# Attention in an 8-core transformer layer: transposed scores per head pair with the projections inside it, 128-row tiles dealt out in turn to the cores, one-pass norm

## What was changed

Attention is rewritten. The two cores of a sequence take alternating tiles of 128 rows; each row is loaded once, with bn_stats for its norm, and q is taken from the same normalised rows. For a pair of heads, k (64 per head), q and v are projected; the pair after it is projected between the pieces of the current pair's attention. Scores are computed as (keys x queries): one step of the loop takes two tiles of 128 keys, one of the core's own and one of the other's, against the rest of a group of 512 queries; there are 72 steps per pair, 576 in all. The bound that is subtracted ahead of the exponential is a further row of the score product. The exponential is written as bf16 and used at once as the moving operand of the value product, whose stationary operand holds 64 columns of v and 64 of ones, so that it also gives the sums. The causal mask is a product in SBUF after the exponential, in the steps on the diagonal. The transposes of the scores, the 512-key mask addition, `qt_sb` and the barrier are gone. `w_out` is applied after all heads, and x, loaded into SBUF ahead, is added there; attention no longer stores to `yout`. The casts of the experts' weights start during the first norm and are paced by their own completion, four in flight. The indirect writes of the token lists have twelve in flight instead of four.

```diff
+def _iterations():
+    out, u = [], 0
+    for p in range(8):
+        for quarter in range(4):
+            for h in range(2):
+                its = [("full", j) for j in range(4 * quarter)]
+                its += [("diag0", 4 * quarter), ("diag1", 4 * quarter + 1), ("diag2", 4 * quarter + 2)]
+                for n, (kind, j) in enumerate(its):
+                    out.append((p, h, quarter, u, kind, j, n == 0, n == len(its) - 1))
+                u += 1
+    return out
+
+
+PIECES = {
+    "full": [(0, 0, 512, 0), (1, 0, 512, 512)],
+    "diag0": [(0, 0, 512, 0), (1, 0, 512, 512)],
+    "diag1": [(0, 0, 384, 0), (1, 0, 384, 512)],
+    "diag2": [(0, 0, 256, 0), (1, 0, 256, 256), (0, 1, 128, 512), (1, 1, 128, 640)],
+}
+MASKED = {"full": [], "diag0": [(0, 512)], "diag1": [(0, 512)], "diag2": [(0, 256), (512, 128)]}
+IPP = 72
+
+
+def _projection():
+    tiles = [("k", c) for c in range(8)]
+    for c in range(4):
+        tiles += [("q", c), ("v", 2 * c), ("m", c), ("v", 2 * c + 1)]
+    subs = []
+    for n, (kind, c) in enumerate(tiles):
+        parts = 4 if kind == "q" else 1
+        for s in range(parts):
+            subs.append((n, kind, c, s, s == parts - 1))
+    return tiles, subs
 
 
 def build_nc():
     nc = bass.Bass("TRN2", target_bir_lowering=False)
     TEN, VEC, SCA, SYN, GPS = nc.tensor, nc.vector, nc.scalar, nc.sync, nc.gpsimd
 
...
+        SYN.wait_ge(pj_done, 24 * 8)
+        SYN.wait_ge(s_done, IPP * 7)
+        for t in range(16):
+            SYN.dma_start(out=xst[:, t * 1024:(t + 1) * 1024],
+                          in_=d_xown[t * 128:(t + 1) * 128, :]).then_inc(xres[t], 16)
+
...
+        for it in range(32):
+            TEN.wait_ge(pa_xn, it + 1)
+            if it >= 2:
+                TEN.wait_ge(pa_xT, it - 1)
             for cc in range(8):
+                ins = TEN.transpose(pbt[:, (it % 2) * 1024 + cc * 128:(it % 2) * 1024 + (cc + 1) * 128],
+                                    pbuf[it % 4][:, cc * 128:(cc + 1) * 128], idn[:])
+            ins.then_inc(pa_tp, 1)
+            if it % 4 == 1 and it > 4:
+                latent(it // 4 - 1)
+        latent(7)
+
+        def project(p, k):
+            n, kind, c, s, last = SUBS[k]
+            out = pj[n % 2]
+            seq = 24 * p + n
+            if s == 0 and seq >= 2:
+                TEN.wait_ge(pj_ev, seq - 1)
+            if kind == "k":
+                ins = TEN.matmul(out[:, 0:512], wkvu[:, p * 128:(p + 1) * 128], latT[:, c * 512:(c + 1) * 512],
+                                 start=True, stop=True)
+            elif kind == "q":
+                for cc in range(2 * s, 2 * s + 2):
+                    ins = TEN.matmul(out[:, 0:512], wq[:, cc * 1024 + p * 128:cc * 1024 + (p + 1) * 128],
+                                     xn1T[:, cc * 2048 + c * 512:cc * 2048 + (c + 1) * 512],
+                                     start=(cc == 0), stop=(cc == 7))
+            elif kind == "m":
+                TEN.wait_ge(k_mx, p + 1)
+                TEN.wait_ge(pj_ev, seq - 1)
+                ins = TEN.matmul(out[0:65, 0:512], kmx[:, 0:65], absq[:], start=True, stop=True)
+            else:
+                for i in range(4):
+                    kt = 4 * c + i
+                    ins = TEN.matmul(out[:, i * 128:(i + 1) * 128], latT[:, kt * 128:(kt + 1) * 128],
+                                     wkvu[:, 1024 + p * 128:1024 + (p + 1) * 128], start=True, stop=True)
+            if last:
+                ins.then_inc(pj_done, 1)
+
+        def scores(g):
+            p, h, quarter, u, kind, j, first, last = ITS[g]
+            if g % IPP == 0:
+                TEN.wait_ge(pj_ev, 24 * (p + 1))
+            if g >= 2:
+                TEN.wait_ge(a_exp, g - 1)
+            rows = 65 if h == 0 else 128
+            for ks, dj, w, off in PIECES[kind]:
+                col = (ks * 16 + j + dj) * 128
+                ins = TEN.matmul(pbS[:, (g % 2) * 1024 + off:(g % 2) * 1024 + off + w],
+                                 kaug[p % 2][h][0:rows, col:col + 128],
+                                 qaug[p % 2][h][0:rows, (quarter + 1) * 512 - w:(quarter + 1) * 512],
+                                 start=True, stop=True)
+            ins.then_inc(s_done, 1)
+
+        def values(g):
+            p, h, quarter, u, kind, j, first, last = ITS[g]
+            if MASKED[kind]:
+                TEN.wait_ge(d_msk, mcount[g])
+            else:
+                TEN.wait_ge(a_exp, g + 1)
+            if first and u >= 2:
+                TEN.wait_ge(d_o, u - 1)
+            n = len(PIECES[kind])
+            for m, (ks, dj, w, off) in enumerate(PIECES[kind]):
+                col = (ks * 16 + j + dj) * 192 + h * 64
+                ins = TEN.matmul(obank[u % 2][:, 512 - w:512], vb[p % 2][:, col:col + 128],
+                                 pbuf[g % 4][:, off:off + w], start=(first and m == 0), stop=(last and m == n - 1))
+            ins.then_inc(v_av, 1)
+
+        TEN.wait_ge(pa_latev, 8)
+        TEN.wait_ge(w_kvu, 16)
+        TEN.wait_ge(w_q, 16)
+        for k in range(NSUB):
+            project(0, k)
+        TEN.wait_ge(c_ones, 1)
+        scores(0)
+        scores(1)
+        for g in range(NIT):
+            if g + 2 < NIT:
+                scores(g + 2)
+            if g >= 1:
+                values(g - 1)
+            if g // IPP < 7:
+                for k in sub_at[g % IPP]:
+                    project(g // IPP + 1, k)
+        values(NIT - 1)
...
+    def att_act():
+        SCA.preload_act_table(AF.Sqrt)
+        for b in range(8):
+            SCA.wait_ge(pa_var, b + 1)
+            var4 = amv[:].rearrange("p (t q) -> p t q", q=2)[:, 4 * b:4 * b + 4, 1]
+            SCA.activation(out=arst[:, 4 * b:4 * b + 4], in_=var4, func=AF.Sqrt,
+                           bias=eps[:, 0:1]).then_inc(pa_std, 1)
+            SCA.wait_ge(pa_rstd, b + 1)
+            for it in range(4 * b, 4 * b + 4):
+                if it >= 4:
+                    SCA.wait_ge(pa_tp, it - 3)
+                SCA.activation(out=pbuf[it % 4][:], in_=xstage[:, (it % 8) * 1024:(it % 8 + 1) * 1024],
+                               func=AF.Identity, scale=arst[:, 32 + it:33 + it],
+                               bias=arst[:, 64 + it:65 + it]).then_inc(pa_xn, 1)
+        SCA.preload_act_table(AF.Exp)
+        SCA.wait_ge(pa_tp, 32)
+        for g in range(NIT):
+            p, h, quarter, u, kind, j, first, last = ITS[g]
+            SCA.wait_ge(s_done, g + 1)
+            if g >= 4:
+                SCA.wait_ge(v_av, g - 3)
+            src = pbS[:, (g % 2) * 1024:(g % 2 + 1) * 1024]
+            if kind == "diag1":
+                SCA.activation(out=pbuf[g % 4][:].rearrange("p (s k) -> p s k", s=2)[:, :, 0:384],
+                               in_=src.rearrange("p (s k) -> p s k", s=2)[:, :, 0:384],
+                               func=AF.Exp).then_inc(a_exp, 1)
+            else:
+                w = 768 if kind == "diag2" else 1024
+                SCA.activation(out=pbuf[g % 4][:, 0:w], in_=src[:, 0:w], func=AF.Exp).then_inc(a_exp, 1)
...
+        for b in range(8):
+            for it in range(4 * b, 4 * b + 4):
+                VEC.wait_ge(pa_x[it % 8], 16 * (it // 8 + 1))
+                for h in range(2):
+                    VEC.bn_stats(out=ast6[:, it * 12 + h * 6:it * 12 + h * 6 + 6],
+                                 in_=xstage[:, (it % 8) * 1024 + h * 512:(it % 8) * 1024 + (h + 1) * 512])
+            VEC.drain()
+            for it in range(4 * b, 4 * b + 4):
+                VEC.bn_aggr(out=amv[:, 2 * it:2 * it + 2], in_=ast6[:, it * 12:(it + 1) * 12])
+            VEC.drain().then_inc(pa_var, 1)
+            if b >= 2:
+                evict_lat(b - 2)
+            VEC.wait_ge(pa_std, b + 1)
+            VEC.reciprocal(arst[:, 32 + 4 * b:36 + 4 * b], arst[:, 4 * b:4 * b + 4])
+            VEC.drain()
+            mean4 = amv[:].rearrange("p (t q) -> p t q", q=2)[:, 4 * b:4 * b + 4, 0]
+            VEC.scalar_tensor_tensor(out=arst[:, 64 + 4 * b:68 + 4 * b], in0=mean4, scalar=-1.0,
+                                     in1=arst[:, 32 + 4 * b:36 + 4 * b], op0=ALU.mult, op1=ALU.mult)
+            VEC.drain().then_inc(pa_rstd, 1)
+            for it in range(4 * b, 4 * b + 4):
+                evict_xT(it)
...
+        def evict_projection(p, n):
+            kind, c = PT[n]
+            src = pj[n % 2]
+            VEC.wait_ge(pj_done, 24 * p + n + 1)
+            lo, hi = slice(0, 64), slice(64, 128)
+            cols = slice(c * 512, (c + 1) * 512)
+            if kind == "k":
+                VEC.tensor_copy(kaug[p % 2][0][lo, cols], src[lo, 0:512])
+                VEC.tensor_copy(kaug[p % 2][1][hi, cols], src[hi, 0:512])
+                VEC.reduce_max(kmxp[:, c:c + 1], src[:, 0:512], axis=AX.X,
+                               apply_absolute_value=True).then_inc(pj_ev, 1)
+                if c == 7:
+                    VEC.drain()
+                    VEC.tensor_reduce(kmxp[:, 8:9], kmxp[:, 0:8], axis=AX.X, op=ALU.max)
```

(202 more changed lines are left out.)

629 lines of the change are left out of this document (126 added, 503 removed).

## The program it belongs to

```python
x = x + attn(layernorm(x))      # x: (4, 4096, 1024) f32
x = x + ffn(layernorm(x))

def attn(x):                    # 16 heads of 64, latent rank 128
    k, v = split((x @ w_kv_down) @ w_kv_up)        # 1024 -> 128 -> 2 x 1024
    q = x @ w_q                                    # 1024 -> 1024
    att = softmax(causal(q k^T / 8))               # per head, 4096 keys
    return (att @ v) @ w_out

def ffn(x):                     # shared expert + top 6 of 32 experts
    shared = (silu(x @ Sg.T) * (x @ Su.T)) @ Sd.T
    w, idx = top_6(softmax(x @ router.T)), renormalised
    return shared + sum_k w_k * expert_idx_k(x)
```

## Where the time went without the edit

| | |
|---|---|
| time, median of 3 runs (lowest to highest) | 3565.32 us (3471.2 to 3567.02) |
| time of the profiled execution | 3458.09 us |
| its span, slowest core | 3457.1 us (cores 3403.2 to 3457.1) |
| busy, share of the span | PE 65%, DVE 40%, ACT 32%, POOL 18% |
| TensorE clock granted, mean of the core | 0.828 |
| DMA of the core | 483.07 MB, mean 140 GB/s |
| chain that ended last, by engine | PE 52%, DMA 14%, DVE 12%, issue 10%, ACT 8% |

### Its profile

How to read it: one execution, slowest core, us unless ns; L and a number is a source line. 1 busy time by engine, 2 the same in 40 slices (tenths; PEclk the granted TensorE clock), 3 DMA queues, 4 the chain that set the end, 5 groups by cost and what they waited for, 6 DMA issues and landing times.

```text
span 3457.1 us, 46093 instructions; the slowest of 8 cores (3403.2 to 3457.1 us)
## 1 busy us (share of the span) xinstructions
PE 2239.3 (65%) x14429; PEld 1180.6 (34%) x14429; DVE 1381.3 (40%) x2338; ACT 1101.5 (32%) x1754; POOL 607.9 (18%) x664
## 2 busy tenths in 40 slices
PE   0141877767767767766666554780799999999300
PEld 0121343434334333433333322330355554555100
DVE  2445343434344344434444446520233333333355
ACT  2202064645545444644442323010122222222100
POOL 0000000000000000000000000244344444444442
PEclk9855888888788788888887756995899999999655
DMA  8545297654837757979910005450588889874798
GB/s 188 172 134 163 56 111 98 74 69 55 110 56 80 99 74 88 106 98 114 111 20 13 25 7 181 82 80 2 199 285 264 305 280 294 282 256 132 227 322 277
DMA packets 125596, 483.07 MB, mean 140 GB/s; under 512 B 45105, under 2 KB 47792, under 8 KB 113536
## 3 DMA queue, kind: packets, MB, share of 16 engines
q0 software_dynamic: 75472, 304.46, 46.2%
q1 hardware_dynamic: 49904, 175.67, 15.9%
HBM read 795.14 MB, written 203.28 MB: 289 GB/s over the span
## 4 chain that ended last, share of the span: by engine, by line
PE 52%; DMA 14%; DVE 12%; issue 10%; ACT 8%; POOL 1%; DVEq 1%; SPq 1%; another core or an unknown queue 0%; ACTq 0%; POOLq 0%
PE pbB L463 8%; PE pbS L517 8%; ACT bigE L536 7%; PE pbB L932 7%; PE pbt L444 6%; PE pbB L938 6%; PE pbS L911 5%; DMA ids<-tab,posu 5%; DMA cb<-ys,posu 4%; DVE bigA L451 4%; DMA xstage<-xseq 3%; PE pbB L582 3%; PE pbt L891 2%; DVE pbS L525 2%; PE pbB L354 2%
## 5 line engine op out<-in xcount | busy, mean ns | idle before, releaser
L536 ACT ACTIVATE bigE<-pbS,nmx,one_sb 128x1024 bf16<-128x1024 f32 (+1 forms) x640 | 711.3, 1115 | 499.4 <-PE pbS L517 286.4
L517 PE MATMUL pbS<-latT,qt_sb 128*128 128x512 bf16 x1152 | 401.8, 448 | 226.5 <-ACT bigE L536 226.1
L451 DVE COPY bigA<-pbt 128x1024 bf16<-128x1024 bf16 (+1 forms) x640 | 388.2, 634 | 329.5 <-PE pbt L444 327.3
L444 PE MATMUL pbt<-identb_sb,bigE 128*128 128x128 bf16 x4608 | 383.3, 239 | 117.3 <-DVE bigA L451 98.0
L444 PEld LDWEIGHTS pbt<-identb_sb,bigE 128*128 128x128 bf16 x4608 | 323.9, 108 | 221.5 <-issue 188.4
L463 PE MATMUL pbB<-bigA,latkm 128*128 128x512 bf16 x1152 | 286.6, 405 | 40.8 <-DVE bigA L451 40.3
L189 POOL DMA_DIRECT2D yout<-xstage x16 | 8.7, 544 | 1621.3 <-DVE xstage L591 1567.7
L982 ACT ACTIVATE ysb<-pbS,wsc 128x1024 f32<-128x1024 f32 x127 | 141.5, 1115 | 426.9 <-PE pbS L911 372.2
L525 DVE TENSOR_TENSOR pbS<-pbS,bigD 128x512 f32<-128x512 f32 x256 | 170.2, 696 | 240.6 <-PE pbS L517 239.4
L517 PEld LDWEIGHTS pbS<-latT,qt_sb 128*128 128x128 bf16 x1152 | 118.1, 104 | 414.9 <-issue 373.9
L932 PE MATMUL pbB<-wbytes,xT 128*128 x1016 | 242.2, 381 | 19.6 <-DVE xT L1201 17.0
(11 more groups left out here) (166 smaller groups left out, 2362.8 us busy)
## 6 DMA issues: line engine op xcount, KB each, us to landing
wgu<-wallg POOLq DMA_DIRECT2D x32, 2048.0 KB, 50.4
ys<-ysb SPq DMA_DIRECT2D x127, 512.0 KB
xstage<-xseq SPq DMA_DIRECT2D x64, 512.0 KB, 4.1
wdn<-walld POOLq DMA_DIRECT2D x32, 1024.0 KB, 59.4
xstage<-xown SPq DMA_DIRECT2D x32, 512.0 KB, 4.5
xownst<-xown SPq DMA_DIRECT2D x16, 512.0 KB, 4.5
yout<-xstage POOLq DMA_DIRECT2D x16, 512.0 KB, 5.2
xst<-yout SPq DMA_DIRECT2D x16, 512.0 KB, 14.4
```

The source lines that it names most:

```text
L444: ins2 = TEN.transpose(pbt[:, half + jj * 128: half + (jj + 1) * 128], Sbuf[:, kc * 128:(kc + 1) * 128], identb[:])
L451: ins2 = VEC.tensor_copy(dst, src)
L517: ins = TEN.matmul(pbS[:, sl:sl + 512], qt_sb[:, h * 128:(h + 1) * 128], latT[:, kj * 512:(kj + 1) * 512], start=True, stop=True)
L536: ins = SCA.activation(out=Sout[:, grp * 1024: grp * 1024 + glen], in_=pbS[:, pp:pp + glen], func=AF.Exp, scale=one_sb[:], bias=nmx8[:, h: ...
```

## Forecast, written ahead of the run

Attention was priced by TensorE's matmuls (1.12 us a step) overlapping the exponential (1.115). Attention's end at 915, plus 60 for output product and norm and 1241 after, gave 2216; 50 for casts and clock made 2265 us, range 2160 to 2420.

## On the chip

Faster: a run takes 27.7% less time than it did.

The changed kernel took 2504.19 us (median of 4 runs, 2499.5 to 2650.36) against 3518.26 us for the kernel before (now 4 runs, 3435.99 to 3567.02). The ratio is 0.7233, 95% interval 0.7149 to 0.7318; in some executions of any kernel one die of the chip is slower, and the ratios here leave these executions out. The forecast was 2265 us, range 2160 to 2420; the direction was right, the time missed by some 240 us. The profiled execution took 2499.5 us, span 2498.5, against 3457.1 before.

The account below looks back on a forecast made before the run.

Parts of the forecast that it names:

- the direction: Whole kernel: faster by over 2% at chance 0.98, within 2% 0.01, slower 0.01.
- The attention term: Attention loop: matmuls and exponential overlap, 1.28 us a step with semaphores, mask waits and projection bursts; 576 steps, 740 us.
- The 1.115 us for an exponential of 1024 columns: Attention step: the one exponential that stays per step, set against matmuls of 1.12 us; both should overlap.
- The strongest way to a slower kernel: Attention: products, exponential and mask in series at half clock, about 3.8 us a step, ending near 3670; slower 0.01.
- the casts as a margin of 50 us: Expert-weight casts: 50 us added for slowed other loads and for stretches of lower clock.
- run 920: Expert-weight casts: 102 MB at 111 GB/s take 920 us from about 70, ending near 990, before the first expert gather.
- Attention was to start at 175 us: Before attention: one-pass norm and latent, 32 tiles at about 4 us, 130 us; first pair's projections 45.
- the first pair's projections: Before attention: bound by VectorE's evictions, 45 us.
- From attention's end to the shared expert's first product I gave 60 us: Behind attention: `w_out` product for 16 tiles and the norm, 60 us, about what reload and norm took.
- 75 us for twelve writes in flight instead of four: Token-list writes: twelve in flight let the lists end when the shared expert does, about 75 us less.
- The part from the shared expert's first product to the end: Last stretch of the kernel: 1316 us remain, less about 75 for the list writes; 1241 in the sum.

## Review

### Why the prediction was wrong

**The direction and the main cause.** The kernel became 28% faster through attention, as forecast: 1671 us became 736. TensorE's busy time in it fell from 1155 to 636 us, of which 383 were the transposes of the scores and 89 a product that moved behind attention. Its idle time fell from 516 to 100 us, with the scores computed two steps ahead of their use and the old chain of transpose, copy and 512-key mask gone. With the scores issued one step at a time and the same work, attention took 2012 us and the kernel 3829 us, since TensorE waited 1.3 us for each exponential and its clock fell to 0.52 (some 740 us of waits and 535 of slower matmuls). With as many columns added as the dropped transposes had (each score product issued twice), attention took 882 us instead of 736 and the kernel 2591. So the look-ahead is what the change cannot do without: with it lost the kernel is slower than before, with the columns put back it is still 0.9 ms faster. How the 935 us divide between dropped work and overlap is not shown: the old kernel was less serial than that run, and VectorE's copies and mask were not put back in any.

**The attention term was right.** I gave 576 steps 1.28 us each, 740 us: TensorE 1.12 us a step, 0.16 more for waits and bursts, the exponential beside it. Measured: 736 us, 1.28 us a step, TensorE busy 1.10 and idle 0.17. One price in it was misread. The 1.115 us for an exponential of 1024 columns was a mean over two widths; the old one took 1.20 us and the new one, without the sum of the row in it, 1.02. This cost nothing, as ScalarE was busy only 543 of the 736 us. The strongest way to a slower kernel that the prediction named, each step in series at half the clock (3.8 us a step), did not occur, but with the scores issued one step at a time it does: 3.49 us.

**The failed step: the casts as a margin of 50 us.** I let the casts of the experts' weights run 920 us from 70 us on, in time for the first gather, and added 50 us for what they do to other loads and for lower clock. They ran 1017 us, from 107 to about 1124, with the DMA engines full; the 111 GB/s of that estimate was all that a core moved in one stretch of 200 us, and the mean over the old attention was 74 GB/s at a DMA share of 0.59. Beside the casts a tile of x (512 KB) takes 34 us to come. Attention was to start at 175 us and started at 344. With the casts issued after the norm it started at 208: 136 us are the casts', 33 my own low price (VectorE clears buffers for 36 us before the first sum, and the first pair's projections took 57 us, not 45). From attention's end to the shared expert's first product I gave 60 us, it took 130. With the casts out of the way when x came in, the output product took 80 us instead of 111, so 31 are the casts', and 39 my price, since TensorE and VectorE take turns there. The casts therefore held up these two stages by 167 us where I had set 50.

**Why moving the casts alone gave nothing.** With the casts after the norm, attention ended near 947 us instead of 1080, but the kernel took 2537 us, no less than the 2504 of the change. The whole gain was lost again where x is added: its 16 loads were issued over 254 us, the output product ended at 1201. Only when the casts also stood still while x came in (72 us) did it end at 1023, and the kernel took 2431 and 2450 us in its two fastest runs, a ratio to the kernel before of 0.7027 instead of 0.7233. So 50 to 70 of the 167 us come back with two waits. The rest was lost again behind the output product, where stores and list writes now met the end of the casts; how much of it is theirs is not shown.

**The list writes.** I took off 75 us for twelve writes in flight instead of four. The size was about right: with four in flight alone put back the kernel took 2584 us, 80 more, of which 63 lie in the list writes themselves. But I took it from the 212 us between first and last write in the kernel before, and in the changed kernel four in flight take 260. So twelve took 197 us where I had counted on 137: 60 us too long. The part from the shared expert's first product to the end came out 47 us too long (1288 us against my 1241). What lengthened the list writes is open.

**The sum.** The misses were 169 us (start of attention), -4 (attention), 70 (output product and norm) and 47 (the rest), together 282. Less the margin of 50 that is 232 above 2265, or 2497. The profiled execution took 2499.5 us.

### What to carry to other kernels

When a rewrite more than halves the time of a stage, look at what ran beside it unseen: here background casts fitted loosely under 1.67 ms of attention (DMA share 0.59); now they take 1 ms and fill all of the 0.74 ms of attention and the stages on both sides. Price each small load that meets such a stream by its share of the queue and not by its own time, and stop the stream at the points where the path waits for a load; to move the stream as a whole only moves the wait. In a chain of product, exponential, product, look first at whether the first product runs ahead: losing two steps of it cost attention 1276 us here, and putting back as many columns as had been dropped cost 146.

### What the runs showed of the hardware

- Two queues with 632 and 633 packets in the same 150 us moved 2.30 and 15.50 MB: the plain loads got 7.4% of the engines beside the casts. Sixteen loads of 512 KB were issued in 14 us on quiet DMA, in 127 to 254 us beside the casts. A tile of x came in every 34 us beside them.
- Casts at a DMA share of 1.00 left alone the pace of an attention loop that moves no data itself: 736 us with them, 737 without.
- TensorE 59% busy in pieces broken by waits of 1.3 us was granted 0.52, and 86% busy 0.90: a stall cost its own time and then doubled the matmuls around it (0.8 us instead of 0.43 for 1024 columns).
- The exponential of 1024 columns from PSUM took 1.02 us without bias tile and row sum, 1.20 with them, plus 0.19 for reading the sum.
